# Cross attention in a decoder layer: key tiles added on GpSimd before the sum, queries split from PSUM, layer norm applied by ScalarE

**Trace summary.** How to read it: one execution, slowest core, us unless ns; L and a number is a source line. 1 busy time by engine, 2 the same in 40 slices (tenths; PEclk the granted TensorE clock), 3 DMA queues, 4 the chain that set the end, 5 groups by cost and what they waited for, 6 DMA issues and landing times. The chain is left out here.

```text
span 2930.3 us, 42954 instructions
## 1 busy us (share of the span) xinstructions
PE 2669.9 (91%) x15280; PEld 1704.4 (58%) x15280; DVE 1871.6 (64%) x2685; ACT 1226.3 (42%) x2120; POOL 452.9 (15%) x592
## 2 busy tenths in 40 slices
PE   7999899999999998588989899998989689999999
PEld 5656565656565655444545455444545268888887
DVE  6776676676767665566877787777777363333332
ACT  4453444444444443345555554555555232222221
POOL 1232323232323233101010100001010000000000
PEclk9999999999999999799999999999999899999999
DMA  3121111111111111311112111111110130000000
GB/s 119 30 51 41 48 43 46 44 45 44 45 44 45 44 30 37 119 44 37 48 51 73 43 47 47 47 47 47 43 51 17 71 133 29 29 32 30 32 33 19
DMA packets 62726, 140.93 MB, mean 48 GB/s; under 512 B 9352, under 2 KB 10376, under 8 KB 57480
## 3 DMA queue, kind: packets, MB, share of 16 engines
q1 hardware_dynamic: 62592, 138.97, 16.0%
HBM read 71.05 MB, written 25.17 MB: 33 GB/s over the span
## 5 line engine op out<-in xcount | busy, mean ns | idle before, releaser
L1803 DVE TENSOR_REDUCE xa_negmax<-xa_p_query 128x1 f32<-128x512 f32 x512 | 343.0, 687 | 180.8 <-PE xa_p_query L1463 175.1
L1648 ACT ACTIVATE xa_prob<-xa_p_key,xa_m_scale 128x512 f32<-128x512 f32 x512 | 335.6, 686 | 187.8 <-PE xa_p_key L1449 182.3
L902 DVE TENSOR_REDUCE sa_negmax<-sa_p_query 128x1 f32<-128x384 f32 (+3 forms) x384 | 227.6, 597 | 196.8 <-PE sa_p_query L491 194.8
L1449 PE MATMUL xa_p_key<-xa_qs,xa_ks 98*128 98x512 f32 x512 | 208.5, 438 | 51.0 <-ACT xa_prob L1648 48.5
L1463 PE MATMUL xa_p_query<-xa_ks,xa_qs 97*128 97x512 f32 x512 | 228.2, 450 | 28.3 <-DVE xa_negmax L1803 25.6
L490 PE MATMUL sa_p_query<-sa_ks,sa_qs 96*128 96x256 f32 (+2 forms) x512 | 216.8, 455 | 8.6 <-DMA sa_ks<-sa_ks 3.2
L1463 PEld LDWEIGHTS xa_p_query<-xa_ks,xa_qs 97*128 97x128 f32 x512 | 97.0, 191 | 187.9 <-DVE xa_negmax L1803 144.5
L2233 DVE SCALAR_TENSOR_TENSOR ff_h<-ff_pu,ff_silu 128x512 f32<-128x512 f32 x96 | 66.4, 692 | 210.0 <-ACT ff_silu L2155 209.7
L356 POOL TENSOR_TENSOR sa_qa_heads<-sa_qa,sa_head_rows 128x512 f32<-128x512 f32 x128 | 139.4, 1120 | 307.0 <-PE sa_p_key L562 307.0
L1449 PEld LDWEIGHTS xa_p_key<-xa_qs,xa_ks 98*128 98x128 f32 x512 | 96.3, 194 | 154.9 <-ACT xa_prob L1648 128.4
L2155 ACT ACTIVATE ff_silu<-ff_pg 128x512 f32<-128x512 f32 x96 | 57.3, 597 | 293.6 <-PE ff_pu L2105 293.6
(11 more groups left out here) (227 smaller groups left out, 5946.6 us busy)
## 6 DMA issues: line engine op xcount, KB each, us to landing
sa_rows<-in_x SPq DMA_DIRECT2D x8, 1024.0 KB, 6.8
sa_qs<-sa_qs SPq DMA_DIRECT2D x32, 256.0 KB, 2.9
sa_ks<-sa_ks SPq DMA_DIRECT2D x32, 256.0 KB, 2.9
sa_res<-in_x SPq DMA_DIRECT2D x8, 1024.0 KB, 5.4
x<-sa_res SPq DMA_DIRECT2D x32, 256.0 KB, 3.3
xa_rows<-x SPq DMA_DIRECT2D x8, 1024.0 KB, 5.6
xa_v_next<-in_ctx SPq DMA_DIRECT2D x8, 1024.0 KB, 5.4
xa_qs<-xa_qs SPq DMA_DIRECT2D x32, 256.0 KB, 2.9
```

The costliest lines, as they stand in the source:

```text
L902: dve.tensor_reduce(dst, src, AX_X, ALU.max, negate=True).then_inc(s["max_made"], 1)
L1449: pe.matmul(p_key[:, n % 2, :], ks[0:ROWS, slot, h, kt * P:(kt + 1) * P], qs[0:ROWS, slot, h, :], start=True, stop=True).then_inc(s["key_s ...
L1648: act.activation(prob[:, n % P_RING, :], p_key[:, n % 2, :], ACT.Exp, scale=m_scale[:, 0:1]).then_inc(s["exp_made"], 1)
L1803: dve.tensor_reduce(negmax[:, h, qt:qt + 1], p_query[:, n % 2, :], AX_X, ALU.max, negate=True)\
```

**Old kernel.**

| what | value |
|---|---|
| time, median of 3 runs | 2932.92 us (2927.77 to 2938.28) |
| time of the profiled execution | 2932.39 us |
| its span | 2930.3 us |
| busy PE / PEld / DVE / ACT / POOL | 2669.9 / 1704.4 / 1871.6 / 1226.3 / 452.9 us |
| 1700 to 2240 us, inside cross attention: PE / DVE / ACT / POOL | 493.44 / 413.70 / 290.49 / 49.56 us |
| granted TensorE clock in that stretch | 0.98 |

**Task.**

```python
def _L0_xattn_ref(q, k, v, src_mask, Wq, bq, Wk, bk, Wv, bv, Wo, bo):   # 16 heads of 32
    qh, kh, vh = proj(q, Wq, bq), proj(k, Wk, bk), proj(v, Wv, bv)      # proj: x @ W + b, split into heads
    scores = jnp.einsum('bhqd,bhkd->bhqk', qh, kh) / jnp.sqrt(jnp.float32(D_K))
    scores = jnp.where(mask == 0, jnp.float32(-1000000000.0), scores)
    probs = jax.nn.softmax(scores, axis=-1)
    ctx = jnp.einsum('bhqk,bhkd->bhqd', probs, vh)
    return ctx.transpose(0, 2, 1, 3).reshape(B, S, D_MODEL) @ Wo + bo

x = x + _L0_xattn_ref(_layernorm(x, axis=-1), ctx_1024, ctx_1024, mask, Wq, bq, Wk, bk, Wv, bv, Wo, bo)
```

**Change tried.** GpSimd adds the probability tiles of the four key tiles head by head into `acc`, and `sums` multiplies ones by `acc` once for a group instead of once for each key tile. The copy `q_all` of the projected queries is gone: ScalarE makes the high part from PSUM with the bias, VectorE the low part also from PSUM, between the last row maxima of the group. The layer norm is applied by ScalarE, with a shift that GpSimd makes by two multiplications, instead of by VectorE. The value bias is multiplied by the output weights once and added to the output bias, so that values are copied from PSUM straight to `v`. The residual buffer holds two tiles instead of four. The core of the diff:

```diff
@@ -1079,12 +1081,12 @@
         rows = a.sb("rows", [P, TT, DIM])
         v_next = a.sb("v_next", [P, TT, DIM])
         v = a.sb("v", [P, TT, DIM])
-        res = a.sb("res", [P, TT, DIM])
+        res = a.sb("res", [P, RES_RING, DIM])
...
+                    pool.wait_ge(s["ln_rstd"], b + 1)
+                    pool.tensor_tensor(shift[:, :], mv[:, :, 0], rstd[:, :], ALU.mult).then_inc(s["ln_scaled"], 1)
+                    pool.wait_ge(s["ln_scaled"], b + 1)
+                    pool.tensor_tensor(shift[:, :], shift[:, :], minus[:, :], ALU.mult).then_inc(s["ln_shift"], 1)
+
...
+                def add_probs(b, g, kt):
+
+                    t = GROUPS * b + g
+                    for h in range(GROUP):
+                        n = GROUP * kt + h
+                        pool.wait_ge(s["exp_made"], STEPS * t + n + 1)
+                        if kt == 1:
+                            at_least(pool, s["summed"], t)
+                            first_part = prob[:, h, :]
                         else:
-                            pool.wait_ge(s["pv_done"], TT * (GROUPS * b - 1) + t + 1)
-                        pool.tensor_tensor(v[:, t, :], v_next[:, t, :], bv_b[:, :], ALU.add).then_inc(s["v_kept"], 1)
-
-                def res_bias(b):
-                    pool.wait_ge(s["res_loaded"], DMA * (b + 1))
-                    for t in range(TT):
-                        pool.tensor_tensor(res[:, t, :], res[:, t, :], bo_b[:, :], ALU.add).then_inc(s["res_ready"], 1)
+                            pool.wait_ge(s["added"], ADDS * t + n - 2 * GROUP + 1)
+                            first_part = acc[:, h, :]
+                        pool.tensor_tensor(acc[:, h, :], first_part, prob[:, n % P_RING, :], ALU.add).then_inc(s["added"], 1)
+
+                def res_bias(b, t):
+                    pool.wait_ge(res_loaded[t % RES_RING], DMA * (res_fills(b, t) + 1))
+                    pool.tensor_tensor(res[:, t % RES_RING, :], res[:, t % RES_RING, :], bo_b[:, :], ALU.add).then_inc(s["res_ready"], 1)
...
+                    for g in range(GROUPS):
+                        if g == 2 and not first:
+                            res_bias(b - 1, 3)
+                        add_probs(b, g, 1)
+                        if g == 1 and not last:
+                            norm(b + 1)
+                        if g == 3:
+                            res_bias(b, 0)
+                            res_bias(b, 1)
+                        add_probs(b, g, 2)
+                        if g == 1 and not first:
+                            res_bias(b - 1, 2)
+                        add_probs(b, g, 3)
...
+                def load_res(b, t):
+
+                    at_least(sp, res_stored[t % RES_RING], DMA * res_fills(b, t))
+                    sp.dma_start(res[:, t % RES_RING, :], token_tile(x1_v, b, t)).then_inc(res_loaded[t % RES_RING], DMA)
...
+                        if g == 1 and not first:
+                            store(b - 1, 0)
+                            load_res(b - 1, 2)
+                            store(b - 1, 1)
+                            load_res(b - 1, 3)
                         if g == 2:
                             if not first:
-                                for t in range(TT):
-                                    store(b - 1, t)
-                            load_res(b)
+                                store(b - 1, 2)
+                                store(b - 1, 3)
+                            load_res(b, 0)
+                            load_res(b, 1)
...
@@ -1473,19 +1511,24 @@
                     t = GROUPS * b + g
                     pe.wait_ge(s["exp_made"], STEPS * t + GROUP * (kt + 1))
                     if g == 0:
-                        pe.wait_ge(s["v_kept"], TT * b + kt + 1)
+                        taken(pe, use_next(b, VALUES[kt]))
                     if kt == 0:
                         at_least(pe, s["y_made"], t)
                     for h in range(GROUP):
-                        pe.matmul(p_out[h * HEAD:(h + 1) * HEAD, :], v[:, kt, g * P + h * HEAD:g * P + (h + 1) * HEAD],
-                                  prob[:, (GROUP * kt + h) % P_RING, :], start=(kt == 0), stop=(kt == TT - 1))
-
-                def sums(b, g, kt):
-
+                        mm = pe.matmul(p_out[h * HEAD:(h + 1) * HEAD, :], v[:, kt, g * P + h * HEAD:g * P + (h + 1) * HEAD],
+                                       prob[:, (GROUP * kt + h) % P_RING, :], start=(kt == 0), stop=(kt == TT - 1))
+                    mm.then_inc(s["pv_done"], 1)
+
+                def sums(b, g):
+
+                    t = GROUPS * b + g
+                    pe.wait_ge(s["added"], ADDS * (t + 1))
+                    if first_of(b) and g == 0:
+                        pe.wait_ge(s["bias_made"], 1)
+                    at_least(pe, s["y_made"], t)
                     for h in range(GROUP):
-                        mm = pe.matmul(p_sum[h * HEAD:(h + 1) * HEAD, :], ones[:, :], prob[:, (GROUP * kt + h) % P_RING, :],
-                                       start=(kt == 0), stop=(kt == TT - 1))
-                    mm.then_inc(s["pv_done"], 1)
+                        mm = pe.matmul(p_sum[h * HEAD:(h + 1) * HEAD, :], ones[:, :], acc[:, h, :], start=True, stop=True)
+                    mm.then_inc(s["summed"], 1)
...
+                pe.wait_ge(s["bias_spread"], 1)
+                for k in range(KT):
+                    mm = pe.matmul(p_sum[:, :], y[:, 0, k * P:(k + 1) * P], staged[3][:, k, :], start=(k == 0), stop=(k == KT - 1))
+                mm.then_inc(s["bias_projected"], 1)
...
@@ -1545,9 +1592,7 @@
                         piece(0, 0, 1)
                         k_steps(2, 3, 4)
                         values(b, g, 0)
-                        k_steps(5)
-                        sums(b, g, 0)
-                        k_steps(6, 7)
...
@@ -1586,7 +1629,7 @@
                         q_next(14)
                         values(b, g, 3)
                         q_next(15)
-                        sums(b, g, 3)
+                        sums(b, g)
                         piece(2, 0, 1)
 
...
+                def normalise(b):
+                    act.wait_ge(s["ln_shift"], b + 1)
+                    for t in range(TT):
+                        act.activation(rows[:, t, :], rows[:, t, :], ACT.Identity, bias=shift[:, t:t + 1], scale=rstd[:, t:t + 1])\
+                            .then_inc(s["ln_done"], 1)
+
...
-                def keep_q(b, c):
-
-                    place = use_group(b, c, "q")
+                def high_q(b, c):
+
+                    t, slot, place = GROUPS * b + c, c % SLOTS, use_group(b, c, "q")
                     filled(act, place)
-                    at_least(act, s["q_lo"], GROUPS * b + c)
-                    act.activation(q_all[:, :], p_work[:, place[0], :], ACT.Identity, bias=bq_c[:, c:c + 1]).then_inc(work_read[place[0]], 1)
-
-                def high_q(b, c):
-
-                    t, slot = GROUPS * b + c, c % SLOTS
-                    taken(act, use_group(b, c, "q"))
                     at_least(act, s["key_scores"], STEPS * (t - 1))
                     for h in range(GROUP):
-                        act.activation(qs[0:HEAD, slot, h, :], q_all[h * HEAD:(h + 1) * HEAD, :], ACT.Copy).then_inc(s["q_hi"], 1)
+                        rows_h = slice(h * HEAD, (h + 1) * HEAD)
+                        act.activation(qs[0:HEAD, slot, h, :], p_work[rows_h, place[0], :], ACT.Identity, bias=bq_c[rows_h, c:c + 1])\
+                            .then_inc(s["q_hi"], 1)
...
@@ -1645,6 +1689,10 @@
                     act.wait_ge(s["key_scores"], STEPS * t + n + 1)
                     if not first_of(t) or n >= P_RING:
                         act.wait_ge(s["pv_done"], TT * t + n // GROUP - 1)
+                    if n < P_RING:
+                        at_least(act, s["added"], ADDS * (t - 1) + n + GROUP + 1)
+                    elif n < P_RING + GROUP:
+                        act.wait_ge(s["added"], ADDS * t + n - P_RING + 1)
                     act.activation(prob[:, n % P_RING, :], p_key[:, n % 2, :], ACT.Exp, scale=m_scale[:, 0:1]).then_inc(s["exp_made"], 1)
 
                 def keep_max(b, c):
...
@@ -1710,15 +1757,15 @@
                         high_next(2)
                         exps(11)
                         high_next(3)
+                        if g == 1 and not last:
+                            normalise(b + 1)
                         exps(12, 13)
                         high_next(4)
                         exps(14, 15)
                         high_next(5, 6)
                         if not last or g < GROUPS - 2:
-                            keep_q(*later(b, g + 2))
+                            high_q(*later(b, g + 2))
                         high_next(7)
-                        if not last or g < GROUPS - 2:
-                            high_q(*later(b, g + 2))
 
...
-                def low_q(b, c):
-
-                    t, slot = GROUPS * b + c, c % SLOTS
-                    for h in range(GROUP):
```

(106 more changed lines are left out.)

26 lines of the change are left out of this document (12 added, 14 removed).

**Estimate beforehand.** TensorE was taken to set the pace in cross attention. Per element -1.8, +3.3, -0.3 and 0 us, about +1.2; seven elements +8, the last about -5, the residual ring about +4: 2938 us, range 2890 to 2980.

**Effect.** Change in run time: +3.8%.

| | before | after |
|---|---|---|
| time, median | 2931.37 us | 3048.67 us |
| ratio, 95% interval | | 1.0377 (1.0352 to 1.0403) |
| profiled execution: time / span | 2932.39 / 2930.3 us | 3042.33 / 3040.6 us |
| busy PE / DVE / ACT / POOL | 2669.9 / 1871.6 / 1226.3 / 452.9 us | 2630.9 / 1896.1 / 1234.3 / 897.4 us |
| mean granted TensorE clock | 0.971 | 0.945 |

The change made the kernel about 111 us slower. The last row is taken from the timeline of TensorE: a head group starts where the row maxima are transposed. The first group became 2.0 us faster, the others 6.6, 5.3 and 2.5 us slower; 12.5 us for an element, 87 us for seven of them.

What follows compares the result with a forecast made beforehand.

Steps and rivals of the forecast that it cites:

- The side: Whole kernel, against the time before: slower 0.40, faster 0.36, within 0.3% 0.24.
- The shorter sums: Sums matmul once per head group: some 100 us less TensorE work over 32 groups, little reaching the end; first group -1.8 us.
- the exponentials and the query split: Per head group, ScalarE's exponentials between key steps 4 and 15 lose about 0.8 us, VectorE's query split another 0.7 us.
- GpSimd is just in time: Adds need 12 x 1.47 = 17.6 us, just the time available; fourth group's sums 2 us late, its net change 0 us.
- The layer-norm chain: Second group: normalising on ScalarE before exponential 12 makes key step 14 wait about 6 us; group +3.3 us.
- The query split: VectorE's split, 4 x 747 ns between the last maxima, delays the next key projection; takes all gain in groups with transposes.
- The last element: Last batch element, counted apart from the other seven: about 5 us faster.
- the residual ring: At the end of the kernel, the ring is reloaded behind stores: about 4 us added.
- the other side: Most of the 100 us survives as waits fall into slack; only the new wait's 43 us are lost: about 2875 us.

**Why the prediction was wrong.**

The prediction was 2938 us, range 2890 to 2980, slower as the likeliest side; the median measured was 3048.67 us, the profiled execution took 3042.33 us, and the differences here are taken from the latter. The side was right and the size far off. The loss has two causes. The first is the new waits that the layer norm on ScalarE and the moved query split bring: with the adds taken out and all else of the change kept, the kernel still took 3044.12 us, 108 us more than the kernel before on the same chip. (The folded value bias and the smaller residual ring are in that too, but the last kernel named below has both and is no slower.) The second is a mechanism that the prediction did not have: GpSimd's adds keep a VectorE operation with two SBUF inputs waiting, the subtraction that makes the low part of the attention output: two of them in a row take about 2 us longer in the third head group of every batch element, and a single one took 10 us in the fourth group of two elements. With one wait added that keeps GpSimd still until that operation is done, the kernel fell to 2985.28 us, 57 us less. The two belong together: what the adds save on TensorE, some 54 us between the kernel without adds and the one with adds and that wait, was lost again to the blocking. With that wait, and layer norm and query split as before, the kernel took 2925.12 us, the time before (ratio 0.9981, 0.9961 to 1.0001). So undoing the blocking first and the new waits second gives 57 and 60 us; in another order the shares differ. What is then left of the change, above all the adds instead of three quarters of the sums, brings some 6 us, within the uncertainty.

Point by point:

- *The shorter sums free some 100 us of TensorE, and little of it reaches the end.* Right as a number, in part for another reason. The matmuls of the sums fell from 130.1 to 35.9 us in 28 groups; only the first group of an element became faster, by 2.0 us (forecast 1.8). But the exponentials and the query split, to which the prediction charged the rest, do not take it all: with GpSimd kept still during the subtractions some 54 us of it reached the end, against the kernel with all sums on TensorE. In the changed kernel as it stands the blocking ate that.
- *GpSimd is just in time, except in the fourth group, where it makes the sums late by 2 us.* Wrong in the mechanism. The adds took 1.28 to 1.33 us, not 1.47, and the sums hardly waited. The step that failed is that GpSimd was looked at only as a producer that may be late, and VectorE's durations were taken over from the kernel before; so the fourth group was put at no change and lost 2.5 us. The durations changed: the subtraction `low_y` went from a median of 682 ns to 1566 ns, at most 9997 ns; without adds it was 682 ns again, longest 693. Operations of VectorE with an input in PSUM kept their times beside the same adds (row maximum 687 and 688 ns, key split 748 and 748 ns). In the kernel before, two such subtractions in a row already took 2.50 us beside GpSimd's residual additions, where they take 1.28 us undisturbed.
- *The layer-norm chain makes the key-score step 14 of the second group wait for about 6 us.* Right: 5.98 us of TensorE idle. Its price was mis-sized: the second group was to lose 3.3 us and lost 6.6. Part of the difference is the clock: it is granted at 0.52 (1.2 GHz) in the 3.8 us behind the wait, in which 9 matmuls run; at the pace of 34 in 6.8 us at 0.99, seen later in the same trace, these would take about 1.8 us, so the slower clock costs an estimated 2 us. The rest was not taken apart. The adds are not the reason, as the same wait was 5.99 us without them. Putting the layer norm back on VectorE brought the group from 38.0 to 35.1 us, but the kernel rose to 3060.84 us, and in its profiled execution the subtraction in the fourth group waited out the adds in every element.
- *The query split takes nearly all the gain in the third group, which is left 0.3 us faster.* Wrong: it became 5.3 us slower. Overlooked was ScalarE's order, in which the four activations for the queries (2.80 us) now run ahead of the last context tile, for which VectorE waits 3.55 us and TensorE behind it 4.03 us. Undoing the split alone brought 42 us. Part of the 5.3 us is the blocking, by which two subtractions take 3.23 us and TensorE waits 3.04 us: with GpSimd kept still during the subtractions the group was 39.2 us, 3.1 less.
- *The last element gains 5 us, and the residual ring costs 4 us at the end.* The first is wrong, as the last element lost 4.1 us; behind it the profiled execution lost 6.4 us, and whether the ring is the reason was not measured. Another 12.3 us lie ahead of the first group, for which the prediction had no term; about half of them lie ahead of cross attention. The prediction's terms add up to +7 us, which on the 2932.92 us it started from gives 2940 and not 2938 us; that changes nothing.
- *On the other side, most of the 100 us survives.* Not in the changed kernel; about half of it, 54 us, did once GpSimd was kept still. The kernel with the adds, that wait and the old layer norm and split was still not faster than before beyond its uncertainty. By its trace, VectorE's layer norm then took 1375 ns an operation beside the adds, in the second group, which stayed 2.7 us above the kernel before.

The Trainium skill, "SBUF — State Buffer", section "Who interferes with whom", says that a VectorE instruction with two SBUF inputs contends with a GpSimd instruction that reads SBUF. The trace agrees on who collides: the subtraction took 682 ns without adds and up to 9997 ns beside them, the row maxima from PSUM 688 ns. By the same page of the Trainium skill, section "SBUF: two separate sides", whichever of the two starts first gets the shared ports for the whole instruction. By itself that would cost an estimated one add, 1.3 us; the measured wait spans seven adds, so the turn did not pass to VectorE between them, and the measurement decides.

How the 60 us divide between layer norm and query split was not measured without the blocking; by groups it is 4.1 us in the second and 3.4 us in the third of each element.

**What to carry to other kernels.**

Before work is moved to GpSimd, list the VectorE operations that run beside it and read two SBUF operands, as the subtraction here (0.68 us alone, up to 10 us), or scale from SBUF to SBUF, as the layer norm (540 and 1259 ns): these it stretched, and a chain of adds that were all ready could hold one of them up for the whole chain. A semaphore that lets such an operation pass first made GpSimd wait 71 us in 22 places and gave 57 us back. If the kernel before already has GpSimd at work, its trace can show such a stretch in small. And when a part of a pipelined order moves to another engine, look for what stands behind it in that engine's fixed order, since that, more than the operation's own time, is what TensorE waited for here.

**What was not expected of the hardware.**

A VectorE subtraction of 682 ns that begins beside GpSimd's adds ends after about 1.4 us in five elements and only after seven adds, 10 us, in two. It stands in the same place of the program and begins 0.8 to 0.9 us ahead of the first of these adds in either case. VectorE's layer-norm operation from SBUF goes from 540 to 1259 ns beside the adds. And the three stops of TensorE that were looked at, of 4.0, 6.0 and 8.5 us, were each followed by about 4 us at a granted clock of 0.50 to 0.52 (1.2 GHz).
